# Two graph layers on one core: the last node stage moved into the loop of the second edge stage

**Profiler page.** How to read it: one execution, slowest core, us unless ns; L and a number is a source line. 1 busy time by engine, 2 the same in 40 slices (tenths; PEclk the granted TensorE clock), 3 DMA queues, 4 the chain that set the end, 5 groups by cost and what they waited for, 6 DMA issues and landing times. The chain is left out here.

```text
span 2720.8 us, 57407 instructions
## 1 busy us (share of the span) xinstructions
PE 2269.9 (83%) x13240; PEld 1622.4 (60%) x13240; DVE 2081.0 (76%) x3676; ACT 1444.5 (53%) x5146; POOL 1623.1 (60%) x1673
## 2 busy tenths in 40 slices
PE   1995787887877877877699699999999999999989
PEld 1653444444444444444584377777777777777768
DVE  5337888888888888887594588888888888888842
ACT  1324444444444444443004577777777777777756
POOL 0007777777777777774400277777777777777720
PEclk9997888888888888888799899999999999999989
DMA  5337888877787877874303333333333333333352
GB/s 166 141 137 233 240 240 237 239 231 238 232 236 232 237 232 231 240 228 142 126 0 112 128 108 107 107 107 107 108 106 107 107 106 107 107 108 106 106 166 75
DMA packets 244639, 430.00 MB, mean 158 GB/s; under 512 B 74066, under 2 KB 156754, under 8 KB 244470
## 3 DMA queue, kind: packets, MB, share of 16 engines
q0 software_dynamic: 106496, 327.26, 40.9%
q1 hardware_dynamic: 138102, 102.28, 12.3%
HBM read 388.98 MB, written 40.39 MB: 158 GB/s over the span
## 5 line engine op out<-in xcount | busy, mean ns | idle before, releaser
L1382 POOL DMA_INDIRECT y_c<-y_table,idx_c x832 | 808.4, 972 | 456.6 <-issue 246.7
L552 POOL DMA_INDIRECT kv_f<-kv_table,idx_f x832 | 786.7, 946 | 476.5 <-issue 264.8
L749 PE MATMUL ps_p_f<-msg_f,sel_f 128*64 128x264 f32 x1664 | 468.1, 560 | 206.5 <-DVE msg_f L606 206.5
L1483 ACT ACTIVATE turns_c<-y_c,ea_c 128x64 f32<-128x64 f32 x1664 | 420.0, 334 | 205.1 <-DMA y_c<-y_table,idx_c 205.0
L1549 PE MATMUL ps_c_c<-sel_c,msg_c 128*128 128x144 f32 x1664 | 413.9, 330 | 93.6 <-DVE msg_c L1438 93.4
L749 PEld LDWEIGHTS ps_p_f<-msg_f,sel_f 128*64 128x64 f32 x1664 | 252.6, 202 | 387.1 <-DVE msg_f L606 220.8
L1553 PEld LDWEIGHTS ps_c_c<-sel_c,msg_c 128*128 128x128 f32 x3328 | 447.9, 192 | 0.0
L1553 PE MATMUL ps_c_c<-sel_c,msg_c 128*128 128x36 f32 x3328 | 443.1, 258 | 0.0
L1549 PEld LDWEIGHTS ps_c_c<-sel_c,msg_c 128*128 128x128 f32 x1664 | 252.3, 192 | 175.4 <-issue 167.3
L718 PE MATMUL ps_q_f<-qw_f,selT_f 64*128 64x256 f32 x1664 | 239.4, 407 | 26.3 <-DVE attn_sum L566 19.0
L685 ACT ACTIVATE part_sums_f<-ps_p_f 128x264 f32<-128x264 f32 x104 | 40.6, 390 | 412.9 <-PE ps_p_f L749 412.9
(11 more groups left out here) (125 smaller groups left out, 3077.6 us busy)
## 6 DMA issues: line engine op xcount, KB each, us to landing
rows_f<-dst_rows SPq DMA_DIRECT2D x208, 64.0 KB
qw_f<-q_table SPq DMA_DIRECT2D x208, 64.0 KB
kv_f<-kv_table,idx_f POOLq DMA_INDIRECT x832
y_c<-y_table,idx_c POOLq DMA_INDIRECT x832
x_sb<-in_x SPq DMA_DIRECT2D x10, 1280.0 KB, 13.4
kv_table<-o_sb SPq DMA_DIRECT2D x50, 256.0 KB, 2.0
q_table<-o_sb SPq DMA_DIRECT2D x50, 128.0 KB, 1.9
y_table<-y_sb SPq DMA_DIRECT2D x50, 128.0 KB, 1.7
```

The source lines that it names most:

```text
L552: gp.indirect_dma_start(kv[:, r, t, :], None, kv_table, bass.IndirectOffsetOnAxis(ap=idx[:, r, t:t + 1].bitcast(U32), axis=0)).then_inc(S. ...
L749: mm = pe.matmul(ps_p[h * SPAN:(h + 1) * SPAN, 0:MSG], sel[:, u, h * HALF + t, :], msg[:, u, h * HALF + t, :], start=t == 0, stop=t == HAL ...
L1382: gp.indirect_dma_start(y[:, m, t, :], None, y_table, bass.IndirectOffsetOnAxis(ap=idx[:, m // 2, q:q + 1].bitcast(U32), axis=0)).then_inc ...
L1483: ins = act.activation(turns[:, r % 2, t, k, :], y[:, r, t, (1 + k) * MUL:(2 + k) * MUL], ACT.Copy, scale=ea[:, bass.ds(g * TS + t, 1), k: ...
```

**Old kernel.**

| what | before |
|---|---|
| time, median of 3 (lowest to highest) | 2721.63 us (2721.03 to 2721.78) |
| the profiled execution's own time, its span | 2722.61 us, 2720.8 us |
| busy share of the span: PE, DVE, ACT, POOL | 83%, 76%, 53%, 60% |
| steps of the convolution at an even pace | from before 1600 us to about 2615 us |
| the chain that ended last, followed back, begins | 2622.16 us, with the transfer of `nodes_after`'s weights |
| first and last matmul of `nodes_after` in that chain | 2628.28 us to 2717.66 us |
| ScalarE's two smaller copies of a tile there (L1864, L1865), mean | 0.306 us, 0.308 us |

**Reference program.**

```python
mid0 = w_a * xg0 * ea0
mid1 = w_b * jnp.einsum('euc,ec->eu', xg1, ea1) * INV_SQRT3
mid2 = (w_c * xg0)[:, :, None] * ea1[:, None, :]
mid3 = (w_d * ea0)[:, :, None] * xg1
...
agg = jax.ops.segment_sum(mids, edge_dst, num_segments=n)
agg = agg * (1.0 / math.sqrt(NUM_NEIGHBORS))
...
o0 = (z0a @ lin2_w00 + z0b @ lin2_w01) * a * inv2
o1 = (jnp.einsum('nuc,uv->nvc', z1a, lin2_w10) + jnp.einsum('nuc,uv->nvc', z1b, lin2_w11)) * a[:, :, None] * inv2
...
out0 = c_s * s0 + c_x * o0
out1 = c_s * s1 + c_x * o1
...
x = x + layer1(...)
```

**Modification.** The node work goes from `nodes_after` into the convolution's step: at steps 20, 24, 28, ... (and beyond the last step) one tile of 128 nodes, whose edges are all added by then, is copied by ScalarE (`take`), multiplied on TensorE (`finish`) into columns 256 to 511 of a bank that `sums` uses, and scaled and added by VectorE (`finish`); SP fetches the tile's earlier part and stores the result. `nodes_after` runs only behind the other, wide form of the loop, which these inputs don't take; a test of the edges' order is added to what selects between the two. Columns of the features are ordered by axis, so that each of the four blocks of the last product fills 128 of 256 columns. `turns` has one buffer instead of two, and `walk` unrolls its first 22 steps instead of 6.

```diff
-                convolution_edges(nc, a, K, acc, y_table, s_turn, signals)
+                convolution_edges(nc, a, K, acc, y_table, skip_table, s_turn, signals)
             with nc.Else():
                 window_places(nc, a, K, 1, "wide", *places)
                 convolution_edges_wide(nc, a, K, acc, y_table, s_turn, signals)
-            nodes_after(nc, a, K, acc, skip_table)
+                nodes_after(nc, a, K, acc, skip_table)
...
+        due = EDGE_TILES // CONV_TILES // UNROLL - FINISH_STEP // UNROLL
+        at = (FINISH_STEP - 1) * CONV_TILES
+        step(v.tensor_scalar(self.due[:, 0:due], K.iota[0:1, 0:due], float(P), float(P), ALU.mult, ALU.add))
+        step(v.tensor_tensor(self.due[:, 0:due], first[:, at:at + due * UNROLL * CONV_TILES:UNROLL * CONV_TILES],
+                             self.due[:, 0:due], ALU.is_lt))
+        step(v.tensor_reduce(self.over[:, 3:4], self.due[:, 0:due], AX_X, ALU.max))
+        step(v.tensor_tensor(K.wide[:, 1:2], self.over[:, 1:2], self.over[:, 3:4], ALU.max))
...
-def walk(eng, step, n, behind):
-    for c in range(UNROLL + 2):
-        step(c, c, 0)
-    with eng.Fori(1, n // UNROLL - 1) as i:
+def walk(eng, step, n, behind, first=1):
+    for c in range(UNROLL * first + 2):
+        step(c, c % UNROLL if c >= UNROLL + 2 else c, c // UNROLL if c >= UNROLL + 2 else 0)
+    with eng.Fori(first, n // UNROLL - 1) as i:
         for j in range(2, UNROLL + 2):
...
+    OUT = AGG1 - 1
+    AHEAD = FINISH_STEP // UNROLL
+    BEHIND = UNROLL * (FULL_TILES - 1) + FINISH_STEP - STEPS + 2
...
+    def tile(g, j, i):
+        if not isinstance(g, int):
+            return i - AHEAD + 1 if j == UNROLL else None
+        n = (g - FINISH_STEP) // UNROLL
+        return n if g % UNROLL == 0 and 0 <= n < FULL_TILES else None
...
-        turns = sb("turns", [P, 2, TS, 3, MUL])
+        turns = sb("turns", [P, TS, 3, MUL])
         dot = sb("dot", [P, TS, MUL])
         msg = sb("msg", [P, 2, TS, 3 * P])
         sel = sb("sel", [P, U, TS, 1 + AXES, W])
+        skip = sb("skip", [P, EMBED])
+        own = sb("own", [P, OUT, P])
+        w_fin = sb("w_fin", [P, OUT, EMBED])
+        nv = sb("nv", [P, NODE_TILES])
...
+            for dst, src in ((w_fin[:, :, :], a["wfin"].rearrange("k p f -> p k f")), (nv[:, :], a["nv"])):
+                sp.dma_start(dst, src).then_inc(S.fin_w, 16)
+            def fetch(n):
+                if exists(n - 1, FULL_TILES):
+                    sp.wait_ge(S.stored, 16 * n)
+                sp.dma_start(skip[:, :], skip_table[bass.ds(n * P, P), :]).then_inc(S.skip, 16)
+            def store(n):
+                sp.wait_ge(S.fin, n + 1)
+                sp.dma_start(a["out"][bass.ds(n * P, P), :], skip[:, :]).then_inc(S.stored, 16)
             def load(i):
                 for m in range(U):
@@ -1359,15 +1396,25 @@
                         sp.dma_start(idx[:, r, :],
                                      a["src_line"][bass.ds(2 * i + r, 1), :, :].rearrange("a p t -> p (a t)")
                                      ).then_inc(S.idx[r], 16)
-                    if not isinstance(i, int):
+                    if exists(i - 1, STEPS):
                         sp.wait_ge(S.hid, U * i + m - U + 1)
                     sp.dma_start(es[0:2 * SCALARS, m, :], a["es"][bass.ds(U * i + m, 1), :, :].rearrange("a k n -> k (a n)")
                                  ).then_inc(S.es[m], 16)
             sp.wait_ge(S.blank, 1)
-            load(0)
-            with sp.Fori(1, STEPS // U) as i:
+            for i in range(AHEAD):
                 load(i)
+            load(AHEAD)
+            fetch(0)
+            with sp.Fori(AHEAD + 1, STEPS // U) as i:
+                load(i)
+                store(i - AHEAD - 1)
+                fetch(i - AHEAD)
+            for n in range(STEPS // U - AHEAD, FULL_TILES):
+                store(n - 1)
+                fetch(n)
+            store(FULL_TILES - 1)
+            sp.wait_ge(S.stored, 16 * FULL_TILES)
...
+            scale = math.cos(math.pi / 8.0) / math.sqrt(2 * MUL) / math.sqrt(20.0)
+            v.wait_ge(S.fin_w, 32)
+            v.tensor_scalar(w_fin[:, 0:2, :], w_fin[:, 0:2, :], scale, None, ALU.mult).then_inc(S.weights, 1)
+            for q, m, c in ((slice(0, MUL), 2, scale / math.sqrt(3.0)), (slice(MUL, P), 2, scale), (slice(0, P), 3, scale)):
+                v.tensor_scalar(w_fin[q, m, :], w_fin[q, m, :], c, None, ALU.mult).then_inc(S.weights, 1)
...
+                v.wait_ge(S.dot, g)
+                v.tensor_tensor(turns[:, :, 0, :], y1[:, :, 0, :],
                                 axes_ps[:, :, 0:1].to_broadcast([P, TS, MUL]),
...
+            def finish(n, u):
+                v.wait_ge(S.skip, 16 * (n + 1))
+                v.wait_ge(S.out, n + 1)
+                v.scalar_tensor_tensor(out=skip[:, :], in0=ps_a[u][:, EMBED:512], scalar=nv[:, bass.ds(n, 1)],
+                                       in1=skip[:, :], op0=ALU.mult, op1=ALU.add).then_inc(S.fin, 1)
             def step(g, j, i):
+                n = tile(g, j, i)
                 r, now, past = j % U, exists(g, STEPS), exists(g - 1, STEPS)
                 if now:
                     project(g, r, i + j // U)
@@ -1461,10 +1521,14 @@
                     plain_messages(r)
                     dot_third(g, r % 2)
                     last_message(g, r % 2)
+                if n is not None:
+                    v.wait_ge(S.out, n + 1)
                 if past:
                     add(g - 1, (j - 1) % 2)
-            walk(v, step, STEPS, 1)
+                if n is not None:
+                    finish(n, (j - 1) % 2)
+            walk(v, step, STEPS, BEHIND, AHEAD)
...
-                if exists(g - 2, STEPS):
-                    act.wait_ge(S.dot, g - 1)
+                act.wait_ge(S.dot, g)
                 for t in range(TS):
                     for k in range(1, 3):
-                        ins = act.activation(turns[:, r % 2, t, k, :], y[:, r, t, (1 + k) * MUL:(2 + k) * MUL], ACT.Copy,
+                        ins = act.activation(turns[:, t, k, :], y[:, r, t, (1 + k) * MUL:(2 + k) * MUL], ACT.Copy,
...
+            def take(n, g):
+                act.wait_ge(S.sum, 3 * min(g - 1, STEPS) if isinstance(g, int) else 3 * (g - 1))
+                if exists(n - 1, FULL_TILES):
+                    act.wait_ge(S.out, n)
+                nodes = bass.ds(n * P, P)
+                act.activation(own[:, 0:3, :], acc[:, 0:3, nodes], ACT.Copy).then_inc(S.own, 1)
+                act.activation(own[MUL:P, 3, :], acc[MUL:P, 3, nodes], ACT.Copy).then_inc(S.own, 1)
+                act.activation(own[0:MUL, 3, :], acc[MUL:P, 4, nodes], ACT.Copy).then_inc(S.own, 1)
             def step(g, j, i):
+                n = tile(g, j, i)
+                if n is not None:
+                    take(n, g)
                 if exists(g, STEPS):
                     project_others(g, j % U, i + j // U)
...
-            def sums(g, r):
+            def sums(g, r, done):
                 pe.wait_ge(S.msg, g + 1)
                 if exists(g - 2, STEPS):
                     pe.wait_ge(S.sum, 3 * (g - 1))
+                if done is not None:
+                    pe.wait_ge(S.fin, done + 1)
...
+            def finish(n, u):
+                pe.wait_ge(S.own, 3 * (n + 1))
+                if exists(n - 1, FULL_TILES):
+                    pe.wait_ge(S.fin, n)
+                for k in (0, 2, 1, 3):
+                    cols = slice(k % 2 * P, (k % 2 + 1) * P)
+                    mm = pe.matmul(ps_a[u][:, EMBED + cols.start:EMBED + cols.stop], own[:, k, :], w_fin[:, k, cols],
+                                   start=k < 2, stop=k > 1)
+                mm.then_inc(S.out, 1)
             def step(g, j, i):
+                n = tile(g, j, i)
                 if exists(g - 1, STEPS):
-                    sums(g - 1, (j - 1) % U)
+                    sums(g - 1, (j - 1) % U, tile(g - 2, j - 2, i) if isinstance(g, int) else i - AHEAD if j == 2 else None)
+                if n is not None:
+                    finish(n, (j - 1) % 2)
                 if exists(g + 1, STEPS):
                     weights(g + 1, (j + 1) % 2)
                 if exists(g + 2, STEPS):
                     hidden(g + 2, (j + 2) % U, i + (j + 2) // U)
             pe.wait_ge(S.inputs, 48)
-            pe.wait_ge(S.weights, 1)
+            pe.wait_ge(S.weights, 5)
             hidden(0, 0, 0)
             hidden(1, 1, 0)
             weights(0, 0)
-            walk(pe, step, STEPS, 1)
+            walk(pe, step, STEPS, BEHIND, AHEAD)
...
+    by_axis = np.concatenate([np.arange(MUL)] + [np.arange(MUL + c, EMBED, 3) for c in range(3)])
...
+        own = slice(MUL * (c + 1), MUL * (c + 2))
+        wys[own, own] = L1["lin1_w1"]
+        wys[own, EMBED + own.start:EMBED + own.stop] = L1["sc_w1"]
+        wfin[(c + 1) // 2, ((c + 1) % 2) * MUL:((c + 1) % 2 + 1) * MUL, own] = L1["lin2_w11"]
         block, low = ((2, MUL), (3, MUL), (3, 0))[c]
```

(50 more changed lines are left out.)

**Outcome.** Change in run time: +1.1%.

| | before | after |
|---|---|---|
| median of 8 executions each (lowest to highest) | 2724.2 us (2721.03 to 2726.85) | 2751.94 us (2740.89 to 2774.11) |
| ratio, 95% interval | 1 | 1.0107 (1.0076 to 1.0139) |
| the profiled execution's own time, its span | 2722.61 us, 2720.8 us | 2748.05 us, 2746.2 us |

The account below looks back on a forecast made before the run. The prediction took GpSimd's gathers to bound the convolution, with VectorE becoming the bound after the change. Sum: 2721.6 - 87 (last stage removed) + 31 (given back in the loop) = 2666 us, range 2638 to 2692 us.

Parts of the forecast that it names:

- 87 us gained at the end: Behind the loop: removing the last stage of 98.6 us, with about 12 us staying behind the last step, gains about 87 us.
- 31 us given back in the loop: In the convolution's loop: VectorE becomes the bound in four-step periods with a tile; 47 tiles give back about 31 us.
- GpSimd's gathers: In the convolution: they bound it before the change, at 5.06 us a step, 20.25 us for four.
- the wait that was forecast: In a tile's step: scaled copies end about 2008.05 us, VectorE asks at 2006.95 us; it loses about 1.05 us more.
- One buffer of scaled copies: In the loop: costs nothing by itself, since ScalarE waits for the rows longer than for the buffer.
- a way to end slower: In the loop: 3 us stall a tile beyond GpSimd's pace, 141 us over 47 tiles, about 2776 us; slower overall 0.04.
- Four steps were put at 20.9 us: In the loop, on VectorE: 4 x 4.83 + 0.55 + 1.05 = 20.9 us, against GpSimd's 20.25 us.
- the forecast's own times: In a tile's step: scaled copies end at about 2008.05 us; VectorE asks for them at 2006.95 us, behind its message.
- they were all put at 4.83 us: In the loop: VectorE needs some 4.83 us a step when nothing is late, an estimate from one step.
- TensorE's work fits into its idle time: In the loop: TensorE's added work, some 0.9 us every four steps, fits into its 9% of idle time.

**Why the prediction was wrong.**

The forecast was 2666 us and faster: 87 us gained at the end, 31 us given back in the loop. The kernel took 2751.94 us against 2724.2 us.

**The main cause.** In every fourth step ScalarE takes a finished tile of 128 nodes out of the sums. These three copies (1.2 us) can't start before VectorE's add, and they were put ahead of the eight scaled copies (2.02 us) that VectorE needs in the same step. ScalarE works through its instructions in order, so VectorE waits 1.67 us in each such step, four steps take 21.92 us in place of 20.34 us, and, through the idle time that this makes on TensorE, TensorE's clock falls to half again and again. Together: 46 x 1.58 us = 72.7 us and 38.4 us, more than the 86.5 us gained. With nothing but these two pieces of ScalarE's work exchanged, the kernel takes 2643.67 us, 3.1% less than before the change, at a period of 20.47 us and full clock throughout the loop.

That ScalarE and VectorE take their instructions strictly in order is also what the Trainium skill states (TensorE: Matmul & The Clock Gate, "Architectural detail: the array is 16× 32×32, not 1× 128×128"); the trace agrees: the scaled copies start at 2014.40 us, 0.03 us behind the last of the tile's copies.

**What held.** The gain at the end was forecast at 87 us and measured 86.5 us. GpSimd's gathers set the pace before (20.25 us for four steps by forecast, 20.34 us measured over 46 periods), and with the change VectorE became the bound by the wait that was forecast, the one for ScalarE's scaled copies. One buffer of scaled copies costs nothing by itself: put into the kernel before alone, it gave 1.0002 (0.9992 to 1.0012). TensorE's added products don't set the pace: with each made twice a period is still 21.9 us. The forecast also named a way to end slower, a stall of 3 us a tile that would make it 2776 us. The measured time lies nearer to that than to 2666 us, but not for that reason alone: the period grew by 1.58 us, and the rest of what the loop lost is the clock.

**The term that was mis-sized: 31 us given back in the loop.** Four steps were put at 20.9 us, and measured 21.92 us. Of the 1.0 us between, 0.6 us is VectorE's wait for the scaled copies: 1.67 us where 1.05 us was written (the forecast's own times, 2008.05 less 2006.95 us, give 1.10 us). The chain from the add's end to the end of the scaled copies is 3.44 us, not 3.2 us (ScalarE starts 0.21 us behind the add, the copies and their gaps take 1.21 us, the scaled copies 2.02 us), VectorE starts 0.10 us behind their end, and it is ready 1.87 us behind the add and not 2.10 us, mostly because its next instruction follows the add 0.20 us sooner than in the step that the forecast went by (2012.91 us, behind an add that ends at 2012.98 us; there 2004.98 us, behind 2004.85 us). The other 0.4 us are the steps without a tile: they were all put at 4.83 us, worked out from one step, and take 4.82, 4.90 and 5.13 us. So about 1.0 us x 46 = 46 us more than forecast, less 4 us because the old pace was put 0.09 us too low: 72.7 us in place of 31 us.

**The term that was missing: TensorE's clock, 38.4 us.** The sum took for granted that TensorE's work fits into its idle time, and asked no further. In the kernel before TensorE waits 0.9 us at most for a message (1700 to 2500 us) and the granted clock is 1.00 from 1665 to 2600 us. In the changed kernel it waits 0.98 us behind each tile's step at full clock, and in nine of the 46 periods the clock is at half for a part: in the first spell, 13.5 us long, the edge weights take 2.08 us in place of 1.14 us and the tile's period is 26.02 us in place of 21.92. Two runs show where that comes from. With each tile's product on TensorE made twice, this idle time is filled, VectorE's wait stays, waits of up to 0.9 us elsewhere stay too, the clock is 1.00 from 1665 to 2672 us, and the kernel takes 2711.89 us, less than without the added work. With ScalarE's order changed TensorE waits 0.4 us at most for a message, and the clock is 1.00 in the loop again. The clock decides the sign: by estimate, the changed kernel's span less its 38.4 us is 2707.8 us, below the 2720.8 us of before. The run with the product made twice, which has the long periods but no spell in the loop, bears that out with 0.9933 of the kernel before (0.9915 to 0.9952).

The Trainium skill has the mechanism in words (TensorE: Matmul & The Clock Gate, "What's actually happening" and "A second HAM failure mode: psum-queue depth-cycling"): the clock has two levels, set by how busy the engine has been lately, and in one kernel short idle times between groups of matmuls made it go to and fro. The trace agrees: 0.51 over the first spell and 1.00 ahead of it, each fall behind a tile's step with its wait of about 0.98 us (1.07 us ahead of the third fall). Why at first one tile's step in nine sets it off and later every second, and whether this one wait counts or TensorE's idle time altogether, these runs don't settle.

**The size of the scatter.** The changed kernel's eight executions spread over 33 us, those of before over 6 us. The shortest two (2740.89 and 2741.82 us) have a mean granted clock of 0.897, the longest (2774.11 us) of 0.879. That the number of spells differs from execution to execution is an estimate, since only one was traced, but it fits: these clocks stand for some 107 us more at half clock in the longest, and at the traced loop's price (38.4 us lost in eight spells, 126 us together) that makes 32 us.

**What to carry to other kernels.**

When work of a finished stage is moved into a loop whose next-slowest engine has under 5% of room, ask of each engine that gets a piece not only whether it has the time, but in which place of its order the piece stands: behind whose result it must wait, and who waits for what comes after it. Here exchanging two pieces on an engine that was 75% busy was worth 108 us by the medians (2751.94 to 2643.67 us), and 104 us between the two traced executions: 46 x 1.45 us of period, 38 us of clock. And a new wait elsewhere can cost twice, as it did here: once by itself, and once more by TensorE's clock, which fell behind the idle time that the wait left on TensorE. So look at the granted clock in the loop before and after.

**What the runs showed of the hardware.**

That TensorE's clock falls in a loop in which it waited 0.98 us once in 21.92 us, and never longer than 1.07 us, was not expected; in the loop before, with waits of up to 0.86 us, it stayed at full clock. Nor was it expected that a needless product of 0.9 us per tile (2.03 us for both, 1.14 us for one) makes a kernel faster (2711.89 us against 2751.94 us). The first spell of half clock, 13.5 us long, lengthened its period by 4.1 us.
